# Score matmuls of the first attention: rounded parts in one fp32r pass, and turns one unit later

### What does this kernel compute?

```python
idx = jnp.arange(s)
dist = jnp.clip(idx[None, :] - idx[:, None], -R, R) + R          # R = 64
pe_k = rel_emb_k[dist]
pe_v = rel_emb_v[dist]
...
q = q / jnp.sqrt(jnp.asarray(hd, x.dtype))                       # hd = 8
score = jnp.einsum('bhqd,bhkd->bhqk', q, k) + jnp.einsum('bhqd,qkd->bhqk', q, pe_k)
attn = jax.nn.softmax(score, axis=-1)
ctx = jnp.einsum('bhqk,bhkd->bhqd', attn, v) + jnp.einsum('bhqk,qkd->bhqd', attn, pe_v)
```

### What was edited?

Queries and keys are each split into an upper part, rounded to fp32r, and a lower part (the rest). Both are written to DRAM (`qk_rows`) and read back so that the 32 rows of a group hold the 8 channels of one head four times: upper and lower query against upper and lower key. A score is then one fp32r matmul over 32 rows where it was an fp32 one over the 32 rows of four heads with three of them masked to zero. The relative scores use a table in parts in the same way and grow from 192 to 256 columns. A constant of each row that the softmax cancels is no longer added to the keys. GpSimd's four masked query copies are replaced by two instructions for the parts. The turn of a unit comes one step later, and in ScalarE's order the copies out of the turn bank stand after the first and after the third exponential, where they stood after the second and the fourth.

```diff
+        qk_rows = nc.dram_tensor("qk_rows", (32, 2, 2, 4, S), F32).ap()
...
-        rel_tab = sb("rel_tab", [P, 2, 3 * R])
+        rel_tab = sb("rel_tab", [P, 2, 4 * R])
...
-            q_of = [sm(f"q0_heads{i}", [P, 4, S]) for i in range(2)]
-            k_of = [sm(f"k0_sides{i}", [P, 2, S]) for i in range(2)]
+            q_of = [sm(f"q0_parts{i}", [P, 4, S]) for i in range(3)]
+            k_of = [sm(f"k0_parts{i}", [P, 4, S]) for i in range(3)]
+            qk = sm("qk0", [P, 2, S])
+            qk_parts = sm("qk0_parts", [P, 2, 2, S])
...
+                def write_parts(b, groups):
+                    sp.wait_ge(parts_made, b + 1)
...
+                    for i in groups:
+                        sp.dma_start(qk_rows[:, :, :, i, :], qk_parts[32 * i:32 * i + 32, :, :, :]).then_inc(parts_written, 16)
+
+                def read_q(b, odd):
+                    sp.wait_ge(parts_written, 64 * (b + 1))
+                    if b >= 3:
+                        sp.wait_ge(lowest, 4 * UB * (b - 2))
+                    sp.dma_start(q_of[b % 3][odd::2, :, :],
+                                 bass.AP(tensor=qk_rows.tensor, offset=0, ap=[[8 * S, 64], [1, 4 * S]])).then_inc(q_in[b % 2], 16)
+
+                def read_k(b, odd):
...
+                    sp.dma_start(k_of[b % 3][odd::2, :, :],
+                                 bass.AP(tensor=qk_rows.tensor, offset=8 * S * odd + 4 * S,
+                                         ap=[[16 * S, 32], [0, 2], [1, 4 * S]])).then_inc(k_in[b % 2], 16)
...
                 for u in range(NU0):
                     write_relative(u)
                     if u >= 1:
                         read_bias(u - 1)
                     b, r = divmod(u, UB)
...
+                    if r in (6, 7) and b + 2 < nb:
+                        write_parts(b + 2, (2 * (r - 6), 2 * (r - 6) + 1))
+                    if 1 <= b and b + 1 < nb:
+                        if r in (1, 2):
+                            read_q(b + 1, r - 1)
+                        if r in (3, 4):
+                            read_k(b + 1, r - 3)
...
-                def query_heads(b):
-                    pool.wait_ge(spare_free, job_no["q", b])
-                    for i in range(4):
-                        ins = pool.tensor_scalar(q_of[b % 2][:, i, :], q_raw[:, :], cview["head_scale"][:, i:i + 1], q_bias[:, i:i + 1],
-                                                 ALU.mult, ALU.add)
-                    ins.then_inc(q_ready, 1)
+                def split(b):
+                    pool.wait_ge(spare_free, job_no["qk", b])
...
+                    pool.tensor_copy(qk_parts[:, 0, :, :].bitcast(F32R), qk[:, :, :]).then_inc(uppers_made, 1)
+                    pool.wait_ge(uppers_made, b + 1)
+                    pool.tensor_tensor(qk_parts[:, 1, :, :].bitcast(F32R), qk[:, :, :], qk_parts[:, 0, :, :], ALU.subtract).then_inc(parts_made, 1)
...
                 for s in STEPS:
-                    u = s - 1
+                    u = s - 2
                     if 0 <= s < NU0:
...
                         exps(s, 0)
-                        exps(s, 1)
                     if 0 <= u < NU0:
                         act.wait_ge(turned, 2 * u + 1)
...
                         act.copy(probsT[:, u % UB // 4, u % 4, 0, :, :].rearrange("p j q -> p (j q)"), PT_ps[:, :]).then_inc(moved0, 1)
                     if 0 <= s < NU0:
+                        exps(s, 1)
                         exps(s, 2)
-                        exps(s, 3)
                     if 0 <= u < NU0:
                         act.wait_ge(turned, 2 * u + 2)
                         act.copy(probsT[:, u % UB // 4, u % 4, 1, :, :].rearrange("p j q -> p (j q)"), PT_ps[:, :]).then_inc(moved1, 1)
+                    if 0 <= s < NU0:
+                        exps(s, 3)
...
                     for j in range(4):
                         rows = slice(32 * j, 32 * j + 32)
-                        ins = pe.matmul(S_ps[:, 512 * j:512 * j + S], q_of[b % 2][rows, i, qt * P:(qt + 1) * P],
-                                        k_of[b % 2][rows, qt, :], start=True, stop=True)
+                        ins = pe.matmul(S_ps[:, 512 * j:512 * j + S], q_of[b % 3][rows, i, qt * P:(qt + 1) * P].bitcast(F32R),
+                                        k_of[b % 3][rows, i, :].bitcast(F32R), start=True, stop=True)
...
-                        ins = pe.matmul(S_ps[:, 512 * j + S:512 * j + S + 3 * R], q_of[b % 2][rows, i, qt * P:(qt + 1) * P],
-                                        rel_tab[rows, qt, :], start=True, stop=True)
+                        ins = pe.matmul(S_ps[:, 512 * j + S:512 * j + S + 4 * R], q_of[b % 3][rows, i, qt * P:(qt + 1) * P].bitcast(F32R),
+                                        rel_tab[rows, qt, :].bitcast(F32R), start=True, stop=True)
...
                 for s in STEPS:
-                    if 0 <= s - 1 < NU0:
-                        turn(s - 1, 0)
                     if 0 <= s - 2 < NU0:
-                        value(s - 2)
-                    if 0 <= s - 5 < NU0:
-                        relative_value((s - 5) // 4, (s - 5) % 4)
-                    if 0 <= s - 1 < NU0:
-                        turn(s - 1, 1)
+                        turn(s - 2, 0)
+                    if 0 <= s - 3 < NU0:
+                        value(s - 3)
+                    if 0 <= s - 6 < NU0:
+                        relative_value((s - 6) // 4, (s - 6) % 4)
+                    if 0 <= s - 2 < NU0:
+                        turn(s - 2, 1)
```

More of the change, by code:

```diff
@@ L47 @@
 NG = E + 1
-CONSTS = {"ident": P, "iota": E, "dump": 8, "distance": S, "head_scale": 4, "mask_rel": 4, "pick_head": 4 * 4 * 32}
+CONSTS = {"ident": P, "iota": E, "dump": 8, "distance": S, "head_scale": 4, "mask_rel": 4, "pick_head": 4 * 4 * 32, "minus_odd": 1}
 NCONST = sum(CONSTS.values())
@@ L107, in program @@
         rel_k = sb("rel_k", [P, 2 * R + 1])
-        rel_tab = sb("rel_tab", [P, 2, 3 * R])
+        rel_tab = sb("rel_tab", [P, 2, 4 * R])
         rel_v = sb("rel_v", [P, (S + P) * C])
-        key_bias = sb("key_bias", [P, 2])
-        q_bias = sb("q_bias", [P, 4])
+        q_bias = sb("q_bias", [P, 1])
         with ExitStack() as pa:
@@ L135, in program @@
             tri_f = sa("tri_f", [P, 2 * P])
+            rel_full = sa("rel_full", [P, 2, 4 * R])
+            rel_upper = sa("rel_upper", [P, 2, 4 * R])
             xn = sa("xn", [P, TP, D])
@@ L224, in _ @@
                 sp.dma_start(tri_f[:, :], io["tri"]).then_inc(tri_in, 16)
-                for half in range(2):
-                    sp.dma_start(rel_k[half * D // 2:(half + 1) * D // 2, :],
-                                 bass.AP(tensor=ek.tensor, offset=0, ap=[[0, H // 2], [n, C], [1, n]])).then_inc(rel_k_in, 16)
+                for j in range(4):
+                    sp.dma_start(rel_k[32 * j:32 * j + 32, :],
+                                 bass.AP(tensor=ek.tensor, offset=0, ap=[[n, C], [0, 4], [1, n]])).then_inc(rel_k_in, 16)
                 def broadcast_gates(p):
@@ L411, in tables @@
                     dve.tensor_copy(tri[:, :], tri_f[:, :])
-                    dve.wait_ge(rel_k_in, 32)
+                    dve.wait_ge(rel_k_in, 64)
                     dve.wait_ge(weights_in, 16)
                     far = (rel_k[:, 2 * R:2 * R + 1], rel_k[:, 0:1])
[L415 to L422, removed]
+                    dve.tensor_scalar(q_bias[:, :], wview["bq"], -(C ** -0.5), None, ALU.mult)
+                    dve.memset(rel_full[:, :, 3 * R:4 * R], 0.0)
+                    dve.tensor_tensor(rel_full[:, 0, 0:R], far[1].to_broadcast((P, R)), far[0].to_broadcast((P, R)), ALU.subtract)
+                    dve.tensor_tensor(rel_full[:, 0, R:3 * R], rel_k[:, 0:2 * R], far[0].to_broadcast((P, 2 * R)), ALU.subtract)
+                    dve.tensor_tensor(rel_full[:, 1, 0:2 * R + 1], rel_k[:, :], far[1].to_broadcast((P, 2 * R + 1)), ALU.subtract)
+                    link(dve.tensor_tensor(rel_full[:, 1, 2 * R + 1:3 * R], far[0].to_broadcast((P, R - 1)),
+                                           far[1].to_broadcast((P, R - 1)), ALU.subtract))
+                    link(dve.tensor_copy(rel_upper[:, :, :].bitcast(F32R), rel_full[:, :, :]))
+                    dve.scalar_tensor_tensor(rel_tab[:, :, :].bitcast(F32R), rel_upper[:, :, :], cview["minus_odd"], rel_full[:, :, :],
+                                             ALU.mult, ALU.add).then_inc(prepared, 1)
                 def add_ffn(p):
@@ L573, in program @@
             sums = [sm(f"sums0_{i}", [P, 2, 4, 4]) for i in range(2)]
-            q_raw = sm("q0_raw", [P, S])
             rinv = sm("rinv0", [P, 2, H])
@@ L627, in program @@
             ctx_moved = semm("context_moved")
-            q_ready = semm("query_heads_ready")
+            uppers_made = semm("upper_parts_ready")
+            parts_made = semm("lower_parts_ready")
+            parts_written = semm("parts_written")
+            q_in = [semm(f"q_parts_in{i}") for i in range(2)]
+            k_in = [semm(f"k_parts_in{i}") for i in range(2)]
```

(83 more changed lines are left out.)

### What did one profiled run look like?

The page is one execution under the profiler, slowest core; times in us unless marked ns, Lnnn a source line. Parts: engine busy times, 40 slices in busy tenths (PEclk is TensorE's granted clock), DMA queues, the critical chain, the costliest instruction groups (busy, mean ns, idle before and its releaser), DMA issues. The chain is left out here.

```text
span 2815.9 us, 90605 instructions
## 1 busy us (share of the span) xinstructions
PE 2422.2 (86%) x34944; PEld 1856.1 (66%) x34944; DVE 1865.7 (66%) x7403; ACT 1649.1 (59%) x5444; POOL 801.0 (28%) x879
## 2 busy tenths in 40 slices
PE   6999997888888888888888883999968888888888
PEld 4888886676666676666666662777745555555555
DVE  7999985567776776676776773111137677676777
ACT  2222222776666676766666671334348787777777
POOL 3555554001111111111111114000044444444442
PEclk9999998999999999999999996999989898898999
DMA  8756533666666666666666662323210000011110
GB/s 252 187 142 161 114 88 71 155 160 151 159 152 153 163 147 151 155 154 154 152 156 147 157 149 72 94 89 104 88 33 24 24 24 24 24 24 24 24 24 17
DMA packets 360915, 305.80 MB, mean 109 GB/s; under 512 B 25384, under 2 KB 328872, under 8 KB 358968
## 3 DMA queue, kind: packets, MB, share of 16 engines
q1 hardware_dynamic: 350008, 272.97, 38.9%
q0 software_dynamic: 10496, 27.28, 3.3%
HBM read 167.47 MB, written 132.69 MB: 107 GB/s over the span
## 5 line engine op out<-in xcount | busy, mean ns | idle before, releaser
L795 ACT ACTIVATE probs<-neg_scores,low 128x256 f32<-128x256 f32 x1024 | 513.2, 503 | 296.7 <-DVE low L926 251.4
L926 DVE CUSTOM_DVE_ANT_0 neg_scores<-scores,rel_bias 128x256 f32<-128x256 f32 x1024 | 373.5, 421 | 322.8 <-PE scores L1077 251.1
L1460 ACT ACTIVATE probs<-neg_scores,low 128x256 f32<-128x256 f32 (+1 forms) x1024 | 453.7, 445 | 177.0 <-DVE low L1492 162.7
L1089 PE MATMUL probsT<-consts,probs 128*128 128x128 f32 x2048 | 339.7, 290 | 85.3 <-ACT probsT_s L812 81.6
L1492 DVE CUSTOM_DVE_ANT_0 neg_scores<-scores,alibi 128x256 f32<-128x256 f32 (+1 forms) x1024 | 304.7, 353 | 138.1 <-remote 85.6
L1089 PEld LDWEIGHTS probsT<-consts,probs 128*128 128x128 f32 x2048 | 233.9, 146 | 139.8 <-ACT probsT_s L812 104.4
L755 POOL TENSOR_SCALAR q_heads<-q_raw,consts,q_bias 128x256 f32<-128x256 f32 x128 | 69.7, 558 | 781.7 <-ACT q_raw L781 781.6
L1560 PE MATMUL probsT<-consts,probs 128*128 128x128 f32 x1536 | 234.8, 292 | 58.0 <-ACT probs L1460 31.2
L277 POOL TENSOR_TENSOR hid<-hid,gate_bc 128x512 f32<-128x512 f32 x160 | 206.7, 1296 | 192.2 <-DVE hid L452 183.8
L1560 PEld LDWEIGHTS probsT<-consts,probs 128*128 128x128 f32 x1536 | 178.8, 148 | 112.0 <-ACT probs L1460 79.6
L303 ACT ACTIVATE th<-gate_up 128x512 f32<-128x512 f32 x160 | 95.8, 599 | 264.2 <-PE gate_up L518 262.5
(11 more groups left out here) (183 smaller groups left out, 4870.7 us busy)
## 6 DMA issues: line engine op xcount, KB each, us to landing
rel_rows<-rel_s SPq DMA_DIRECT2D x256, 192.0 KB
rel_bias<-rel_rows SPq DMA_DIRECT2D x256, 192.0 KB, 3.6
gate_bc<-gate_rows SPq DMA_DIRECT2D x32, 1024.0 KB, 10.2
rel_rows<-rel_s SPq DMA_DIRECT2D x256, 128.0 KB
rel_bias<-rel_rows SPq DMA_DIRECT2D x256, 128.0 KB, 3.5
packed<-ffn_in SPq DMA_DIRECT2D x8, 1280.0 KB, 15.1
xe<-packed SPq DMA_DIRECT2D x16, 640.0 KB, 4.2
expert_out<-ye POOLq DMA_DIRECT2D x16, 640.0 KB, 6.9
```

The source lines that it names most:

```text
L795: act.activation(probs[s % 3][:, j, :], neg[s % 2][:, j, :], ACT.Exp, bias=low[s % 3][:, j:j + 1], scale=-1.0, accum_out=sums[s // UB % 2] ...
L926: dve.tensor_tensor_reduce(neg[s % 2][:, j, :], S_ps[:, 512 * j:512 * j + S], bias_of(s)[:, j, :], 1.0, 3e38, ALU.add, ALU.min, low[s % 3] ...
L1089: ins = pe.transpose(PT_ps[:, j * P:(j + 1) * P], probs[u % 3][:, j, kt * P:(kt + 1) * P], ident)
L1460: act.activation(probs[s % 3][:, j, 0:w], neg[s % 3][:, j, 0:w], ACT.Exp, bias=low[s % 3][:, j:j + 1], scale=-1.0, accum_out=sums[g % 2][: ...
```

### How long did it take before?

| what | value |
|---|---|
| median of 3 runs (range) | 2819.45 us (2806.0 to 2819.95) |
| the profiled execution, its span | 2817.64 us, 2815.9 us |
| page, busy share of the span: PE, DVE, ACT, POOL | 86%, 66%, 59%, 28% |
| window 1200 to 1400 us, busy: PE, DVE, ACT, POOL | 172.23, 139.60, 135.12, 35.81 of 200 us |
| same window: granted TensorE clock, DMA share | 0.95, 0.63 |
| exponential (128x256), mean of one | 503 ns |
| score matmul (L1067), relative score matmul (L1077), mean of one | 445 ns, 334 ns |

### Did it help?

Change in run time: +1.3%.

The kernel after takes 2845.71 us (median of 10 runs, 2839.89 to 2868.24) against 2818.87 us before: a ratio of 1.0126, 95% interval 1.0091 to 1.0162. The profiled execution took 2854.56 us, with a span of 2852.8 us.

A forecast was written before the change was run, and what follows sets the result against it. A ring through four engines was taken to set the pace, shortened to 3.3 us but held above a 3.85 us DMA floor; 4.2 instead of 4.80 us over 256 units saves 154 us: 2665 us, range 2580 to 2750 us.

The forecast's parts named there:

- So I expect 4.2 us per unit: First attention: each of 256 units takes 4.2 us instead of a mean of 4.80 us, 154 us less in all.
- the condition that the bias has to land within two units: First attention: the bias must land within two units, after copy, write and a read of 3.7 us, lengthened by load.
- The half microsecond of the later turn: First attention, ScalarE: the copy stands behind one exponential instead of two, 0.5 us less per unit.
- the ring through ScalarE: First attention: minimum, exponentials, ScalarE's copy, turn, scores and relative scores; 4.48 us per unit, to fall to about 3.3 us.
- 0.7 us less: First attention, TensorE: scores and relative scores, 0.53 and 0.50 us, become one pass each, together 0.7 us less.
- 0.8 us of all DMA engines per unit: First attention: writing and reading back the parts adds about 0.19 MB per unit, 0.8 us of all DMA engines.
- floor of 3.85 us per unit: First attention, DMA engines: 0.8 us for the parts on top of 3.0 us of transfers bounds the unit at about 3.85 us.
- The way that was named to a slower kernel: First attention: added packets crowd bias transfers, VectorE waits every unit; unit 4.95 us, kernel 2858 us; slower given 0.06.
- the 0.3 us of the forecast: First attention, TensorE: scores and relative scores become one fp32r pass each, 256 columns needing about 0.15 us.

### Why was the prediction wrong?

The forecast was 2665 us, 154 us less than before; 2845.7 us were measured, 26.8 us more.

**The main cause.** The relative scores go from VectorE's copy to DRAM and come back as the bias of a later unit, and that way already set much of the pace before the change. Its terms after the change, in one instance: minima and copy 2.34 us, 1.40 us more through the write until the read is issued, 5.34 us for its second half's issue, the landing and the start of the minimum, 9.08 us for two units, 4.54 us per unit. The trace names no releaser for the end of that one; in the 22 units where it shows the bias coming last, the median is 9.4 us. The change made TensorE's part shorter, and VectorE then waited for the bias: the wait for scores fell from 124.8 to 43.1 us in 600 us, the waits for the bias and of unknown origin rose from 29.2 to 96.3 us, and fell to 17.4 us once the bias had one unit more. With the relative scores computed one unit earlier and nothing else changed, the changed kernel went from 2845.7 to 2754.3 us, and the old one only from 2814.2 to 2778.9 us. That is the shown cause of the slowdown, since with the bias out of the way the change is 24.6 us faster than the old kernel. Of the 181 us between forecast and measurement it accounts for 91 us; the rest lies in the terms below.

**The step that failed** was "So I expect 4.2 us per unit", set against a mean of 4.80 us and taken times 256 units. The forecast named the condition that the bias has to land within two units, but summed only part of its way and compared its 4.2 us with the wrong number. The sum for the load after is 2.3 us of minima and copy, 1.4 us to the issue of the read, 0.65 us to its second half, 4.5 us to landing and 0.1 us to the start: 9 us for two units, 4.5 us each, where 4.2 us stood. With the 3.7 us to landing of the trace before it would have been 8.1 us, 4.0 us each. But where the trace before shows the bias coming last, two units already took a median of 8.6 us, and after the change 9.4 us: 1.3 and then 2.0 us from the copy to the issue of the read, 4.8 and then 5.2 us from there to the landing of both halves. And the 4.80 us hold what neither ring explains: 13 of the 231 units from the fourth sequence on took over 6.5 us in either kernel, some 65 us together beyond 4.3 us each, or 0.28 us in the mean. The other units took 4.48 us before and 4.58 us after. Like with like, a ring of 4.5 us stood against units of 4.5 us, and there was nothing to gain. The old trace said so: in 25 of 58 units the bias came last. A list of waits that gives the scores 125 us and the bias 22 us looks like a single limit; here the second stood directly behind the first.

**The later start was left out of the sum.** The parts of two sequences go out to DRAM and back ahead of the first relative scores. The first minimum came 17.8 us later, about half of the 36.9 us between the two profiled executions. With one of the two trips taken from the start it came 5.9 us earlier again, and the kernel took 2831.8 us.

**The half microsecond of the later turn was no gain.** It was counted as saved in the ring through ScalarE. With the bias out of the way, the turn's lag alone left the old kernel where it was (2778.9 and 2785.6 us, on two chips), and without the lag the changed one took 2758.4 us against 2754.3 us. Moving the copy forward by one exponential shortened one edge of the ring; which other edge took its place wasn't shown.

**The fp32r pass was the right mechanism, too large in size.** From the start of the scores to the minimum, 0.7 us less was forecast; with the bias out of the way the median fell from 1.19 to 0.66 us, 0.53 us less. Of that the units kept about 0.2 us (4.58 to 4.38 us), and the kernel 24.6 us, later start and added traffic included. The projection of queries and keys in one job instead of two came with the parts, and its share wasn't run apart. What holds the rest wasn't settled: with the bias gone the scores come last again (67.3 of 90.6 us), and VectorE, ScalarE and TensorE are all 74 to 81% busy.

**Transfers.** The forecast had 0.8 us of all DMA engines per unit for the parts; the queue's share rose from 59.6% to 71.5% of 600 us, or by 0.6 us per unit. Its floor of 3.85 us per unit wasn't reached by the mean unit of any run (4.38 us at the least). With the transfers of the parts left out from the fourth sequence on the kernel took 2826.3 us, so they cost 20 to 25 us; the bias then landed 0.4 to 0.7 us sooner. The way that was named to a slower kernel, VectorE waiting for the bias, was what happened, but the reason given, the crowd of new packets, was the smaller part: without them VectorE still waited 84.9 us in 600 us for the bias and for unknown causes, where it was 96.3 us with them. The length of the way itself was the larger part. The Trainium skill, DMA: Bandwidth & Descriptors, "Anatomy of one DMA", fits a transfer that GpSimd issues as about 2 us plus its bytes over the bandwidth and puts most of those 2 us down to confirming that the last byte has landed. The bias is issued by the sync engine, for which that section gives no fit; by the one for GpSimd the 192 KB of a bias half would take 2.45 us, an estimate from that page. The trace has 3.7 us before and 4.5 us after, and decides.

**The clock followed, it didn't lead.** In the first attention TensorE spent 104 us at the lower of its two levels (1.2 of 2.4 GHz) before, 227 us after, and 146 us once the wait for the bias was removed. In the window 1200 to 1400 us TensorE was busy 172, 159 and 163 us in these three kernels, with a granted clock of 0.95, 0.90 and 0.95. Part of the time at the lower level belongs to the 13 long units, in every kernel: in the kernel after, a half turn at one of them took 1.09 us right behind 4.06 us of waiting for ScalarE, where 0.66 us is usual. Lower stretches that don't touch a long unit or the 10 us behind it come to 25 us before, 100 us after, and 33 us with the wait for the bias removed. The Trainium skill, TensorE: Matmul & The Clock Gate, Part 1, says that the slow state is the default and that activity releases it. These traces agree in direction: the lower clock grew with TensorE's waiting and shrank with it. What the lower clock by itself costs here wasn't measured.

### What carries over to other kernels?

Sum every ring that ties two steps of a loop, the ones through DRAM too, and compare the sum with the period before taking work off any engine: where two rings lie within some per cent of each other, shortening one alone buys next to nothing. A transfer in such a ring is hidden by starting it a unit earlier, and that one number was worth 91 us in the changed kernel and 35 us in the old one, while the cheaper arithmetic was worth 25 us. A split that sends data through DRAM can also lengthen the start, once, in front of everything: here by 17.8 us.

### What did the runs show of the hardware that was not expected?

Four heads' scores appear as eight matmul records in fp32 and as four in fp32r, of 445 and 392 ns in the mean. TensorE's time from the start of the scores to the end of the relative scores fell from 1.03 to 0.50 us in the units of the timelines (medians of all units: 1.04 and 0.51 us), by half and not to the 0.3 us of the forecast, though the relative scores grew from 192 to 256 columns.

In each of four kernels (before, after, and both with five units ahead) 13 units of the first attention from the fourth sequence on took over 6.5 us, about one in each 16 units, together 61 to 67 us above 4.3 us each. At one of them in the kernel before, TensorE stood several times for 0.4 to 1.2 us between relative values, with nothing to wait for in the trace; at one in the kernel after, VectorE idled 4.02 us with no releaser in the trace, while TensorE waited the 4.06 us named above. No run was made on that.
